# Projecting the first tile's queries twice instead of moving them, selecting reciprocals by products, and another order at both ends

## The edit

- Tile 0's queries are projected once with the weights as loaded (`wq_raw`) and once with the halves of every head exchanged (`wq_back`, gathered from memory by two transfers of 32-column pieces ahead of the rotary tables). The sum of both, each times its table, is the rotated query in place, with no transfer. The sums of the rotated queries of later tiles stay as they were.
- The reciprocals are taken straight from the result of "sums" and spread by eight products with selecting matrices of 64 rows (`pick_row`). "sumT", ScalarE's copy and its spreading are gone.
- The mask's second product covers 64 columns instead of 128.
- The first two blocks of `wmod` are loaded and used apart from the other four; silu comes ahead of ScalarE's loads.
- At the end, sums and their spreading go by group, an expert's products ("expert") are apart from its mixing on VectorE ("mix"), and the last products stand ahead of the last top 2.
- TensorE does 28 products of ones ahead of its first stage and 10 ahead of the first norm's transposes.

```diff
-    order = [("mod",), ("stats1", 0), ("stats1", 1), ("norm1", 0), ("norm1T", 0), ("tab", 0), ("kv", 0), ("q", 0, 0),
-             ("q", 0, 1), ("norm1", 1), ("norm1T", 1), ("tab", 1), ("kv", 1), ("q", 1, 0), ("cast", 0)]
+    order = [("silu",), ("stats1", 0), ("mod", 0), ("stats1", 1), ("norm1", 0), ("norm1T", 0), ("tab", 0), ("kv", 0),
+             ("q0", 0), ("norm1", 1), ("q0", 1), ("q0", 2), ("norm1T", 1), ("q0", 3), ("tab", 1), ("cast", 0)]
     order += [("max", 0, m) for m in range(len(max_jobs(0)))]
-    order += [("mT", 0), ("gates",), ("cast", 1)]
+    order += [("q", 1, 0), ("mT", 0), ("kv", 1), ("rope", 1, 0), ("cast", 1)]
...
-    order += [("norm2", 7), ("sums", 15), ("pv_more", 31, 1), ("norm2T", 7), ("sumT", 15), ("pv_more", 31, 2), ("rT", 15),
-              ("expert", 6, 1), ("wo", 15), ("stats2", 8), ("router", 7)]
-    order += [("top", 7, k) for k in range(TOPS)]
-    order += [("norm2", 8), ("norm2T", 8), ("combT", 7), ("bias", 7), ("router", 8), ("expert", 7, 0)]
-    order += [("top", 8, k) for k in range(TOPS)]
-    return order + [("combT", 8), ("bias", 8), ("expert", 7, 1)]
+    order += [("norm2", 7), ("sums", 15, 1, 2), ("pv_more", 31, 1), ("norm2T", 7), ("pv_more", 31, 2),
+              ("rT", 15, 1, 2), ("pv_more", 31, 3), ("take", 15), ("wo", 15), ("stats2", 8), ("router", 7), ("expert", 6, 1),
+              ("norm2", 8)]
+    order += [("top", 7, k) for k in range(2)] + [("mix", 6, 1, 0, 4)]
+    order += [("top", 7, k) for k in range(2, TOPS)] + [("mix", 6, 1, 4, EXPERTS)]
+    order += [("norm2T", 8), ("combT", 7), ("router", 8), ("bias", 7), ("expert", 7, 0), ("expert", 7, 1)]
+    order += [("top", 8, k) for k in range(4)]
+    for k in range(4):
+        order += [("mix", 7, 0, 2 * k, 2 * k + 2), ("top", 8, 4 + k)]
+    return order + [("combT", 8), ("bias", 8), ("mix", 7, 1, 0, EXPERTS)]
...
             sp.dma_start(ident_sb[:], ident).then_inc(loaded["ident"], 16)
+            for h in range(2):
+                sp.dma_start(wq_raw[:, h * BANK:(h + 1) * BANK], wq[:, h * BANK:(h + 1) * BANK])\
+                    .then_inc(loaded[f"wq{h}"], 16)
+            for h in range(2):
+                sp.dma_start(wq_back[:].rearrange("p (n s d) -> p n s d", s=2, d=HALF)[:, :, h, :],
+                             wq.rearrange("p (n s d) -> p n s d", s=2, d=HALF)[:, :, 1 - h, :]).then_inc(loaded["back"], 16)
...
                         for half in range(2):
                             for e in range(2):
...
-                                at = e * BANK + n * width + width - T
-                                last = nc.tensor.matmul(to[:, at:at + T], ident_half[rows, half, :],
-                                                        mask_half[rows, half, :], start=False, stop=(half == 1))
+                                at = e * BANK + (n + 1) * width
+                                last = nc.tensor.matmul(to[:, at - T + half * DH:at], ident_half[rows, half, :],
+                                                        mask_half[rows, half, half * DH:T], start=False, stop=(half == 1))
...
+                elif name == "q0":
+                    i = stage[1]
...
+                    rows = h1T[:, 0].rearrange("p b t -> p (b t)")
+                    for c in range(2):
+                        own = slice((2 * i + c) * T, (2 * i + c + 1) * T)
+                        for s, weights in enumerate((wq_raw, wq_back)):
+                            at = s * BANK + c * 2 * T
+                            last = nc.tensor.matmul(to[:, at:at + 2 * T], weights[:, own], rows, start=True, stop=True)
...
                 elif name == "rT":
-                    p = stage[1]
-                    pe.wait_ge(recips_spread, p + 1)
-                    to, filled = take(stage)
-                    for g in range(2):
-                        for i in range(4):
-                            n = 4 * g + i
-                            last = nc.tensor.transpose(to[:, n * T:(n + 1) * T],
-                                                       recips_wide[:, n].rearrange("p e d -> p (e d)"), ident_sb[:])
+                    _, p, g0, g1 = stage
+                    wait_taken(pe, ("sums", p, g0, g1))
...
+                    for i in range(4):
+                        for g in range(g0, g1):
+                            rows = slice(g * DH, (g + 1) * DH)
+                            last = nc.tensor.matmul(to[:, g * BANK + i * T:g * BANK + (i + 1) * T],
+                                                    pick_row[rows, i].rearrange("p e d -> p (e d)"), recips[rows, :],
+                                                    start=True, stop=True)
...
+            pe.wait_ge(ones_set, 1)
+            for _ in range(28):
+                nc.tensor.matmul(X[BUFFERS - 1][:, 0:T], ones_r[:], ones_r[:], start=True, stop=True)
             for stage in ORDER:
+                if stage == ("norm1", 0):
+                    for _ in range(10):
+                        nc.tensor.matmul(X[BUFFERS - 1][:, 0:T], ones_r[:], ones_r[:], start=True, stop=True)
...
+                elif name == "q0":
+                    i = stage[1]
...
+                    nc.vector.tensor_tensor(q_cos[:, i % 2], from_[:].rearrange("p (s n t) -> p s n t", s=2, n=4),
+                                            table[:, 0, 0:2, :].unsqueeze(2).to_broadcast([T, 2, 4, T]), ALU.mult)\
+                        .then_inc(free_of(stage), 1)
...
+                elif name == "sums":
...
+                    nc.vector.reciprocal(recips[rows, :], from_[rows, 0:T]).then_inc(free_of(stage), 1)
```

More of the change, by code:

```diff
@@ L120, in program_order @@
     for p in range(PARTS - 1):
-        at(before, 2 * p + 2, "sums", p)
-        at(before, 2 * p + 2, "sumT", p)
-        at(after, 2 * p + 2, "rT", p)
+        at(before, 2 * p + 2, "sums", p, 0, 2)
+        at(after, 2 * p + 2, "rT", p, 0, 2)
         at(before, 2 * p + 3, "wo", p)
@@ L135, in program_order @@
     at(before, 0, "q", 1, 1)
+    at(before, 0, "mod", 1)
+    at(before, 0, "rope", 1, 1)
+    at(after, 0, "gates")
     at(after, 0, "cast", 2)
     at(after, 1, "cast", 3)
-    at(after, 0, "scale_wo")
+    at(after, 1, "scale_wo")
     at(after, 2, "scale_we")
@@ L175, in program_order @@
     at(before, 31, "expert", t, 0)
+    at(before, 31, "mix", t, 0, 0, EXPERTS)
+    at(before, 31, "sums", 15, 0, 1)
+    at(before, 31, "rT", 15, 0, 1)
     for G in range(GROUPS):
@@ L779, in stage_ @@
                     t, b = divmod(p, 2)
-                    act.wait_ge(q_fed[b], 128 * (t + 1))
+                    if p == 0:
+                        for g in range(2):
+                            act.wait_ge(q_first, 2 * g + 2)
+                            nc.scalar.copy(q_r[:, 0, :, 2 * g:2 * g + 2, :], qT[:, 0, 0, :, 2 * g:2 * g + 2, :]).then_inc(q_cast, 1)
+                        return
+                    act.wait_ge(q_fed[b], 128 * t) if t >= 1 else act.wait_ge(q_first, 4)
                     if p >= 2:
@@ L809, in stage_ @@
                     last.then_inc(free_of(stage), 1)
-                elif stage == ("q", 0, 0):
-                    for half in range(2):
-                        act.wait_ge(q_sum, half + 1)
-                        for c in range(2, 4):
-                            turn_heads(act, 0, 0, c, half)
                 elif name == "top" and stage[2] == 5:
@@ L843, in _ @@
                     nc.scalar.activation(mask_half[:], half_f[:, 1], ACT.Copy, scale=-1.0).then_inc(masks_ready, 1)
+                elif stage == ("tab", 1):
+                    for h in range(2):
+                        act.wait_ge(loaded[f"wq{h}"], 16)
+                        nc.scalar.copy(wq_sb[:, 2 * h:2 * h + 2].rearrange("p g s c d -> p g c s d"),
+                                       wq_raw[:, h * BANK:(h + 1) * BANK].rearrange("p (g c s d) -> p g c s d", g=2, c=4, s=2))\
+                            .then_inc(wq_turned, 1)
+                elif stage == ("cast", 1):
+                    for g in range(2):
+                        rows = slice(g * DH, (g + 1) * DH)
+                        last = nc.scalar.copy(pick_row[rows], ident_sb[rows, rows].rearrange("p (e x) -> p x e", e=2)[:, 0:4, :]
+                                              .unsqueeze(3).to_broadcast([DH, 4, 2, DH]))
+                    last.then_inc(pick_ready, 1)
         @block.vector
@@ L956, in stage_ @@
                         .then_inc(free_of(stage), 1)
[L957 removed]
+                elif name == "sums":
+                    _, p, g0, g1 = stage
+                    from_ = wait_full(dve, stage)
+                    if p >= 1:
+                        wait_full(dve, ("rT", p - 1, 0, 2))
+                    rows = slice(g0 * DH, g1 * DH)
+                    nc.vector.reciprocal(recips[rows, :], from_[rows, 0:T]).then_inc(free_of(stage), 1)
+                elif name == "rT" and stage[1:3] != (15, 1) or name == "take":
                     p = stage[1]
+                    stage = ("rT", 15, 1, 2) if name == "take" else stage
```

(3 more changed lines are left out.)

241 lines of the change are left out of this document (114 added, 127 removed).

## The program it belongs to

```python
h = layernorm(x) * (1 + ca) + sa                     # sa .. gb = silu(c) @ wmod, per batch
q, k, v = heads(h @ Wq), *split(h @ Wkv)             # 16 heads of q, one of k and v
sim = (rope(q) * scale) @ rope(k).T                  # masked above the diagonal
x = x + ga * (softmax(sim - max(sim)) @ v).merged @ Wo
h = layernorm(x) * (1 + cb) + sb
x = x + gb * sum_e comb[:, e] * (h @ expert_w[e].T + expert_b[e])   # comb: top 2 of softmax(h @ gate_w.T)
```

## The kernel as it stood

| What | before |
|---|---|
| time, median of 3 runs (lowest to highest) | 581.57 us (580.38 to 581.8) |
| the profiled execution: time / span | 581.0 us / 579.0 us |
| busy: TensorE (PE), GpSimd, VectorE, ScalarE | 533.6, 367.6, 353.5, 244.6 us |
| PE busy in 0 to 37 us, up to the first unit | 21.8 us |
| PE busy in 37 to 80 us | 32.2 us |
| PE busy in 80 to 520 us (440 us) | 434.75 us |
| GpSimd, VectorE busy in 80 to 520 us | 315.81, 287.96 us |
| PE busy in 546 to 579 us (33 us) | 21.6 us |
| mean granted TensorE clock, 563 to 571 us | 0.50 |

### Profiler output for the unedited kernel

How to read it: one execution, slowest core, us unless ns; L and a number is a source line. 1 busy time by engine, 2 the same in 40 slices (tenths; PEclk the granted TensorE clock), 3 DMA queues, 4 the chain that set the end, 5 groups by cost and what they waited for, 6 DMA issues and landing times.

```text
span 579.0 us, 12180 instructions
## 1 busy us (share of the span) xinstructions
PE 533.6 (92%) x4980; PEld 397.9 (69%) x4980; DVE 353.5 (61%) x646; ACT 244.6 (42%) x360; POOL 367.6 (63%) x265
## 2 busy tenths in 40 slices
PE   4685969999999999999999999999999999898974
PEld 4573757767677777786777867777777767576741
DVE  2463827767767776766757766866766481644644
ACT  3224334543454354544354533462373364264320
POOL 2326455647657776767779678776986886774410
PEclk9788989999999999999999999999999999999986
DMA  7722012102010201010100100101000000000000
GB/s 201 174 52 55 11 28 57 32 8 56 11 37 6 56 6 37 3 37 6 27 16 2 37 6 10 34 1 28 10 6 7 1 1 1 6 1 6 6 6 9
DMA packets 27014, 15.83 MB, mean 27 GB/s; under 512 B 16584, under 2 KB 22352, under 8 KB 26960
## 3 DMA queue, kind: packets, MB, share of 16 engines
q1 hardware_dynamic: 25232, 13.72, 10.1%
q10 hardware_dynamic: 1728, 1.35, 0.9%
HBM read 5.61 MB, written 1.05 MB: 12 GB/s over the span
## 4 chain that ended last, share of the span: by engine, by line
PE 82%; DVE 8%; POOL 4%; ACT 3%; issue 2%; ACTq 1%; DVEq 0%; POOLq 0%
PE X L491 21%; PE X L466 20%; PE X L460 7%; PE X L512 6%; PE X L682 5%; PE X L637 5%; PE X L581 4%; DVE max_neg L866 3%; PE X L625 2%; PE X L519 2%; PE X L601 2%; PE X L566 1%; PE X L675 1%; POOL q_cos L1179 1%; POOL we_g L1148 1%
## 5 line engine op out<-in xcount | busy, mean ns | idle before, releaser
L1131 POOL TENSOR_TENSOR P_sum<-P_sum,P 128x1024 f32<-128x1024 f32 x74 | 177.2, 2395 | 10.6
L726 ACT ACTIVATE P<-X 128x1024 f32<-128x1024 f32 x144 | 146.8, 1022 | 57.1 <-PE X L466 55.3
L863 DVE TENSOR_REDUCE max_part<-X 128x2 f32<-128x1024 f32 (+3 forms) x108 | 127.2, 1184 | 51.7 <-PE X L519 31.6
L466 PE MATMUL X<-qT,kT 64*128 64x256 f32 x1152 | 150.6, 380 | 0.0
L491 PE MATMUL X<-P,v_sb 128*64 128x256 f32 x1120 | 127.5, 382 | 0.2 <-DVE max_part L863 0.2
L466 PEld LDWEIGHTS X<-qT,kT 64*128 64x128 f32 x1152 | 112.5, 189 | 14.9
L491 PEld LDWEIGHTS X<-P,v_sb 128*64 128x64 f32 x1120 | 77.7, 137 | 42.8 <-issue 4.6
L512 PE MATMUL X<-k_r,q_r 64*128 64x512 f32 (+3 forms) x384 | 91.2, 486 | 0.7 <-ACT q_r L783 0.7
L1121 POOL TENSOR_SCALAR_AFFINE_SELECT P<-P 128x1024 f32<-128x1024 f32 x28 | 30.7, 1095 | 94.9 <-ACT P L726 94.9
L790 ACT COPY o_raw<-X 128x512 f32<-128x512 f32 x32 | 18.8, 587 | 132.0 <-PE X L491 132.0
L1128 POOL TENSOR_TENSOR P_sum<-P 128x1024 f32<-128x1024 f32 x28 | 66.2, 2366 | 11.1 <-ACT P L726 10.2
(11 more groups left out here) (117 smaller groups left out, 558.5 us busy)
## 6 DMA issues: line engine op xcount, KB each, us to landing
qT<-q_cos SPq DMA_DIRECT2D x124, 64.0 KB, 2.0
rows<-sin_k_dram SPq DMA_DIRECT2D x24, 64.0 KB, 2.9
out_dram<-out_sb SPq DMA_DIRECT2D x16, 64.0 KB, 1.5
x_sb<-x_dram SPq DMA_DIRECT2D x2, 384.0 KB, 4.2
rows<-cos_k_dram SPq DMA_DIRECT2D x8, 64.0 KB, 2.3
P<-wq_dram ACTq DMA_DIRECT2D x2, 256.0 KB, 4.7
P<-wo_dram SPq DMA_DIRECT2D x1, 512.0 KB, 5.8
P<-expert_w_dram SPq DMA_DIRECT2D x1, 512.0 KB, 6.6
```

Of the source, the lines that this page charges most:

```text
L466: last = nc.tensor.matmul(to[:, e * BANK + c * 2 * T:e * BANK + (c + 1) * 2 * T], kT[rows, b, kb * T:(kb + 1) * T], qT[rows, j % 2, b, c, ...
L726: nc.scalar.activation(P[u % RING][:], X[AT["unit", G, i][0]][:], ACT.Exp, scale=SCALE).then_inc(probs, 1)
L863: nc.vector.tensor_reduce(max_part[:, int(c0 > 0), :, i0:i1], chunks, AX.X, ALU.max)\
L1131: nc.gpsimd.tensor_tensor(total, total, P[u % RING][:], ALU.add).then_inc(summed, 1)
```

## On the chip

New time over old: 1.0074, so slower.

The kernel after takes 585.2 us (median of 5, 582.55 to 586.7), the kernel before 581.16 us beside it; the ratio is 1.0074, with a 95% interval of 1.0051 to 1.0098. The change costs 0.7%, where 3.4% of gain was forecast.

A forecast was written before the change was run, and what follows sets the result against it. Chains across engines were taken to bound both ends, TensorE the middle. Start 8 us, middle 8 and end 5 sum to 21 us, less a little for collisions: 561.5 us, range 555 to 569.

The forecast's parts named there:

- the middle: Between both ends, TensorE bound: mask 3.4 us, spreading 3 us, "sumT" transposes another 2 us, together about 8 us gained.
- The first unit about 8 us earlier: Start: projecting in place needs no transfers, tile 1 leaves the chain, first statistics start earlier; first unit about 8 us earlier.
- the exchanged weights ahead of the tables: Start: 512 KB in 128-byte pieces go ahead of the tables, which may eat the first 2 or 3 us.
- the ones should mend that: Start: products before 14 us run at half rate, the keys' four taking 2.08 us; ones should mend it.
- Middle, the mask: Mask's groups: half as many columns in two of four products saves about 0.03 us, 128 times: 3.4 us.
- Middle, the spreading: Spreading reciprocals: eight products in two row halves take 0.86 us instead of about 1.07, 3 us over 16 parts.
- the two terms together: Middle: 3 us from shorter spreading over 16 parts and another 2 us from the dropped "sumT" transposes.
- Nothing else there is near its limit: Middle: the gains of about 8 us come through, as nothing but TensorE is near its limit there.
- about 5 us: End: expert products, most transposes and last products leave the chain; less half-rate products and VectorE's mixing, about 5 us gained.
- The rival: Late gathered weights push the first unit back 8 us, VectorE's reciprocals block its queue: 584 us; chance of slower 0.02.

The follow-up runs named there:

- five reorderings: On the kernel after: last spreading behind experts, gates and a rounding behind tile 2's norm, ScalarE's early work reordered, tables first; 572.41 us, ratio 0.9846.
- the other reorderings: On the kernel after: last spreading behind tile 6's experts, gates behind tile 2's norm, ScalarE's early work reordered; 577.2 us, ratio 0.9933.

## Looking back

### Why the prediction was wrong

The main cause of the slower time is one position in the list of stages. The change put the spreading of the last part's first reciprocals ahead of work that TensorE had ready. VectorE takes those reciprocals only behind its own sums of exponentials, so TensorE stood still for 3.24 us near the end and then worked at half its clock, for 3.4 us in one trace and 6.8 us in another. With that spreading moved behind the bias and expert products, and nothing else changed, the kernel took 578.7 us instead of 585, faster than the 580.6 before. The start was the second cause: with the gates' stage moved as well, 576.3 us.

The forecast missed by more than this loss. It added up 8 us for the start, 8 for the middle and 5 for the end; the trace shows 3.3 us lost, 3.75 us gained and 2.2 us lost, and a typical execution loses 2.7 us more. Even with five reorderings, at both ends, the kernel took 572.4 us, 7.9 us less than before and not 20.

- **"The first unit about 8 us earlier."** The first unit started 1.3 us earlier, its exponential 0.3 us later, the second group's 8.0 us later, and 3.3 us of that were left at the second tile. The step that failed is the equation of a shorter chain with an earlier end: every engine works through its stages in one order, and the new order put other waits in the way. The one that was foreseen, the exchanged weights ahead of the tables, came as foreseen, 2.76 us; with the tables loaded first the keys' products started 3.0 us earlier, and a kernel that already had the other reorderings went from 577.2 to 572.5 us. The others were not foreseen: a wait of 2.23 us for ScalarE's rounding of queries, with a granted clock of 0.50 behind it from 28 to 32 us, where sixteen products of the projection took 3.51 us instead of 2.05; ScalarE's selecting matrices and a rounding ahead of the first exponential; and the gates and another rounding, which waits for a transfer, ahead of tile 2's norm. Moving the selecting matrices and the rounding out of the way, in a kernel with the gates already moved, gained nothing, because the rounding that waits for a transfer then held the same queue: 577.2 us against 576.3. No run put the old projection of the first tile's queries back, so what the doubled projection gave or cost by itself is not shown.
- **Products before 14 us at half rate: "the ones should mend that".** The keys' four products took 1.91 us against 2.08: hardly. The wait for the tables behind the ones was not the reason: with the tables first and no such wait they took 1.82 us, against 1.03 us for four of the same kind later in that kernel. Without the ones the whole kernel took 585.3 us, the same. The step that failed took products of ones as work that raises the rate.
- **Middle, the mask: half as many columns in two of four products, 3.4 us.** It saved nothing that the time shows, 580.9 against 580.6 us. A pair of these products advances the chain by 0.05 us whether it has 64 or 128 columns. Leaving out one of the two pairs saved 4 to 5 us, leaving out both 9.9. The step that failed took the cost as proportional to columns, where it was the count of products of this height. The count alone isn't the price: half as many products of 128 rows made the kernel 20.6 us slower.
- **Middle, the spreading: 0.86 instead of 1.07 us for a part.** Eight products with selecting matrices took 1.16 us, the eight transposes 1.09. What did pay was the rest of that part: no transposed copy, and no wait for ScalarE to spread. Put into the kernel before alone, it made it 0.64% faster, 3.7 us, against 5 us for the two terms together; 1.6 us of that is a single wait that the last group had before.
- **"Nothing else there is near its limit."** Over the whole stretch it was so, and it misled just behind its end: there TensorE waited for ScalarE's spreading before and for VectorE's reciprocals after.
- **End: "about 5 us".** The reordered tail did gain, 3.3 us: from the last addition to x to the end of the span it was 17.7 us instead of 21.0. The stall ahead of it took more than that. With the stall taken out, the time from the last group's first exponential to the end was 46.3 us, against 48.1 before: 1.9 us gained, not 5. One cost was put at nothing: by group, four selecting products in one half of the rows take 1.16 and 1.08 us, each as long as all eight in both halves.
- **The rival: 584 us.** Its time came near the measured 585.2 us by luck. It had the first unit 8 us late, where it came 1.3 us early, and reciprocals that block VectorE's queue, where the queue blocked the reciprocals; the new reciprocals and their spreading alone made the kernel before faster.

What stays open: why TensorE's clock falls during the very last products. Products of ones in three of the waits ahead of them didn't change it, 5.39 us for the eight products with them, 5.40 without; but ones didn't raise the rate at the start either, so this doesn't clear the waits. How much of the 6.6 us that moving the spreading gave is the wait itself and how much the lower clock behind it was not separated by a run; two traces of the same kernel, with the same wait, differ by 2.7 us behind it. An estimate from the rows of the traces: 2.5 us of wait (3.24 less the 0.78 that is left), and for the lower clock behind it 1.6 us in the quicker trace and 3.3 us in the other, which lost another 1.0 us at the last products. These sums, 4.1 and 6.8 us, are what the last stretch was longer than with the spreading moved, 4.1 and 6.9 us.

### What to carry to other kernels

Where engines work through one list of stages in order, price a new stage at its place: ask for each engine what stands behind it in that engine's queue, and when the thing it waits for will be ready by the trace; a wait costs most where a low clock follows it. A narrower product is worth nothing when the rate of products, not their columns, sets the pace, so read the pitch of a group in the trace before counting columns, and count products of the same height in rows. When one cause of a wait is taken away, look at what stands next in the same queue before expecting the time back.

### What the runs showed of the hardware

- Adding a mask by products that use all 128 rows, among products that use 64 rows in pairs, made a group 0.2 us longer (0.38 to 0.59 us at 384 columns) though there were half as many of them; the kernel took 601.7 instead of 581.2 us.
- Four f32 products of 64 rows in one half of the rows took 1.16 us, and eight in both halves 1.16 us too.
- A pair of bf16 products of 64 rows with their own weights made a group 0.05 us longer with 128 columns (0.19 to 0.24 us), and the group was 0.24 us with 64 columns too.
- At the start 28 products of ones took 6.24 us, 0.22 us each; in the tail, at a granted clock of 1.00, nine took 1.20 us, 0.13 us each. With 38 of them and no wait ahead, the keys' four products took 1.82 us, against 1.03 us later. The granted clock's row reads 1.00 at the start all the same: there the rate shows in the products' own times only.
- VectorE's reciprocal of 128 columns took 0.95 us, of 16 columns 0.24 us (means over the 16 parts).

```profile
L954 DVE RECIPROCAL recips<-X 128x128 f32<-128x128 f32 x16 | 15.2, 948 | 1.5 <-PE X L607 1.3
```

- A wait of 3.24 us was followed by a granted clock of 0.50, the lower of the two levels, and how long it stayed there differed from one execution to the next with the same wait: in one trace it was back at 1.00 from 550 us on, in the other only from 552 us on.
